# Two-layer cross-attention on one core: keys and values of all four batches prepared together, compact copies in memory

## What was changed

The loop over batches is gone. The host hands over the context a second time, transposed, so that no row has to be turned on PE. The keys of all four batches (616 columns) are projected together from the unscaled context; the row norms and the mask multiply them afterwards, on DVE (`key_chain`), and ACT and DVE split them (`key_hi`, `key_lo`). Nothing is copied into images on the engines: keys and values are stored compactly in memory (`keys_d`, `stacks_d`, `keys1_d`, `values_d`, `rest_d`, `values1_d`, `rest1_d`), and the loads put them in their places, with more and smaller DMAs; the zeros and ones between them are set once by POOL and DVE. The remainder group now takes the last 32 of the 154 keys, with the first six of them masked. The value projections stand among the maxima of tile 0 (`first`). Weights are loaded in another order. In the repeated step the order of all engines' lists differs in places (ACT: the second half of `x_hi` later, three of the four `y_sq` after `hidden`, two after `neg_max`; SP: image loads ahead of the stacks, output stores at the end; PE: the maxima's turn two chunks earlier), and a unit of layer-1 values multiplies the remainder by four 32 x 32 tiles where one 128 x 128 matmul stood.

```diff
+            def load_blocks0(f):
                 for j in range(4):
+                    row = bass.ds(batch_of(f) * P + 32 * j, 32)
+                    sp.dma_start(Kblk[32 * j:32 * j + 32, :, j * SK:(j + 1) * SK],
+                                 keys_d[row, 0:G0 * SK].rearrange("d (m k) -> d m k", m=G0)).then_inc(blk0_in, 16)
...
+            def store_stacks():
+                for j in range(4):
+                    sp.dma_start(stacks_d.rearrange("d (n j k) -> j d n k", j=4, k=SK)[j],
+                                 KT[32 * j:32 * j + 32, :, :, :, :].rearrange("d b q m k -> d (b q m) k")).then_inc(stacks_out, 16)
...
+            store_keys()
+            sp.wait_ge(pool_zero, 4)
+            sp.wait_ge(dve_ones, 2)
+            sp.wait_ge(keys_out, 16)
             load_blocks0(0)
+            store_stacks()
+            sp.wait_ge(stacks_out, 16 * 4)
             load_keys0(0)
+            sp.wait_ge(pre_act, PRE_ACT.upto(0, "wq3"))
+            sp.wait_ge(pre_dve, PRE_DVE.upto(0, "wq3"))
+            load_weight("w2")
+            sp.wait_ge(pre_pe, PRE_PE.upto(0, "vvr"))
+            store_values()
+            store_values1()
+            store_keys1()
+            sp.wait_ge(values_out, 16 * (B + 1))
             load_values0(0)
+            sp.wait_ge(values1_out, 16 * (B + 1))
+            sp.wait_ge(keys1_out, 16)
             load_image1(0)
+            sp.wait_ge(keys_rest_out, 16)
             step(0, None, None)
...
+            def key_chain(m):
+                src = pairs[K_PAIR[m]][:, :, 0:UNIT]
+                kf = KF[:, m % 2, :, :]
+                pe_done(f"k{m}")
+                dve.tensor_tensor(kf.rearrange("p (h b) k -> p h b k", h=2), src.rearrange("p h (b k) -> p h b k", b=2),
+                                  rmask.rearrange("p (h b) k -> p h b k", h=2), ALU.mult).then_inc(pre_dve, 1)
+                done(f"kt{m}")
+                dve.tensor_reduce(ksum[:, m % 2, :], kf, AX.X, ALU.add).then_inc(pre_dve, 1)
+                done(f"ks{m}")
+                dve.tensor_tensor(kmean[:, m % 2, :], ksum[:, m % 2, :], cntr[:, :], ALU.mult).then_inc(pre_dve, 1)
+                done(f"km{m}")
+                for b in range(B):
+                    ins = dve.scalar_tensor_tensor(kf[:, b, :], inv[:, b, :], kmean[:, m % 2, b:b + 1], kf[:, b, :],
+                                                   ALU.mult, ALU.add)
+                ins.then_inc(pre_dve, 1)
...
-            def values1_rest(b_, g):
+            def values1(b_, g):
...
-                pe.wait_ge(act_b, ACT_B.upto(b_, f"er{g}"))
-                pe.matmul(bank_o[:, :], V1r[:, g, :], Pr[:, 8 + g, :], start=True, stop=False)
-
-            def values1(b_, g):
                 pe.wait_ge(act_b, ACT_B.upto(b_, f"e{g}3"))
                 for j in range(4):
-                    ins = pe.matmul(bank_o[32 * j:32 * j + 32, :], V1[:, 4 * g + j, :], Pr[:, 4 * g + j, :],
-                                    start=False, stop=True)
+                    pe.matmul(bank_o[32 * j:32 * j + 32, :], V1[:, 4 * g + j, :], Pr[:, 4 * g + j, :],
+                              start=True, stop=False)
+                for j in range(4):
+                    rows = slice(32 * j, 32 * j + 32)
+                    ins = pe.matmul(bank_o[rows, :], V1r[rows, g, :], Pr[rows, 8 + g, :], start=False, stop=True)
                 ins.then_inc(pe_b, 1)
```

More of the change, by code:

```diff
@@ L656, in _, with weight_hi, small_hi @@
-            weight_hi_part(2)
-            started(act)
+            def weight_hi(n):
+                _, g, dst = BIG[n]
+                act.wait_ge(weight_in[n], 16)
+                for c in range(C):
+                    act.activation(dst(0, c), stage[n][:, c, :], ACT.Copy,
+                                   scale=WS if g is None else g[:, c:c + 1]).then_inc(pre_act, 1)
+            def small_hi(n):
+                act.wait_ge(small_in[n], 16)
+                act.activation(SMALL[n][1](0), stage_small[n], ACT.Copy, scale=WS).then_inc(pre_act, 1)
@@ L1195, in step @@
                 if a is not None:
+                    spread(a, 3)
+                if f is not None:
+                    maxima(f, 7)
+                    q_lo(f, 2)
+                if a is not None:
                     o_norm(a, 3)
+                if f is not None:
+                    for n in range(8, 10):
+                        maxima(f, n)
                 if b_ is not None:
@@ L1596, in step @@
                 if b_ is not None:
-                    for n in range(6, 8):
-                        max_unit1(b_, n)
+                    max_unit1(b_, 7)
+                if a is not None:
+                    scores(a, 3, 0)
+                if b_ is not None:
+                    max_unit1(b_, 8)
                 if f is not None:
@@ L1622, in step @@
                         max_unit1(b_, n)
-                if a is not None:
-                    for n in range(2):
-                        scores(a, 3, n)
-                if f is not None:
-                    max_unit(f, 1)
                 if a is not None:
@@ L1705, in step @@
                         project_out1(b_, n)
+                if f is not None:
+                    for n in range(13, 15):
+                        max_unit(f, n)
                 if a is not None:
+                    project_out(a, 2, 3)
                     project_out(a, 3, 0)
@@ L1727, in step @@
                 if b_ is not None:
-                    for n in range(2, 4):
-                        hidden(b_, 0, n)
+                    hidden(b_, 0, 0)
                 if f is not None:
```

1121 lines of the change are left out of this document (643 added, 478 removed).

## The computation

```python
def layer0(query, context, mask, Wq, Wk, Wv, Wo, g_q, g_c, g_out):     # 16 heads of 32
    q_norm, c_norm = rmsnorm(query, g_q), rmsnorm(context, g_c)
    Q, K, V = heads(q_norm @ Wq), heads(c_norm @ Wk), heads(c_norm @ Wv)
    scores = einsum('bhqd,bhkd->bhqk', Q, K) * hd ** -0.5
    attn = softmax(where(mask, scores, -inf))
    return rmsnorm(query + merge(attn @ V) @ Wo, g_out)

def layer1(X, context, W_q, W_k, W_v, W_o, w1, b1, w2, b2):            # 8 heads of 16, no mask
    ctx = softmax(heads(X @ W_q) @ heads(context @ W_k).T * 0.25) @ heads(context @ W_v)
    Y = X + merge(ctx) @ W_o
    return relu(Y @ w1.T + b1) @ w2.T + b2 + Y
```

## The kernel as it stood

| | us |
|---|---|
| median of 3 runs | 1602.92 (1602.77 to 1603.5) |
| the profiled execution | 1602.87 |
| its span, first to last instruction | 1600.8 |
| PE busy | 1426.4 (89%) |
| DVE busy | 1124.2 (70%) |
| ACT busy | 676.2 (42%) |
| POOL busy | 283.8 (18%) |
| chain that ended last: PE, DVE, issue | 66%, 14%, 12% |

### Profiler output for the unedited kernel

How to read it: one execution, slowest core, us unless ns; L and a number is a source line. 1 busy time by engine, 2 the same in 40 slices (tenths; PEclk the granted TensorE clock), 3 DMA queues, 4 the chain that set the end, 5 groups by cost and what they waited for, 6 DMA issues and landing times.

```text
span 1600.8 us, 26878 instructions
## 1 busy us (share of the span) xinstructions
PE 1426.4 (89%) x8208; PEld 599.3 (37%) x8208; DVE 1124.2 (70%) x2284; ACT 676.2 (42%) x1325; POOL 283.8 (18%) x292
## 2 busy tenths in 40 slices
PE   2554586999999999999999999999999999999967
PEld 2443222343434344343434343434343434343322
DVE  8886544777858686868686877777777868685634
ACT  2313242535354545454445444443535353543422
POOL 0000021212122222222212112121212122220201
PEclk9766787999999999999999999999999999999978
DMA  6224304040413323130505050505050504121010
GB/s 208 100 112 189 113 0 119 11 139 18 125 47 103 78 86 91 59 96 30 133 11 168 10 167 10 145 10 160 10 164 17 146 32 120 35 66 37 1 37 27
DMA packets 78140, 129.16 MB, mean 81 GB/s; under 512 B 11828, under 2 KB 44468, under 8 KB 75548
## 3 DMA queue, kind: packets, MB, share of 16 engines
q1 hardware_dynamic: 78108, 128.76, 27.1%
HBM read 52.91 MB, written 27.18 MB: 50 GB/s over the span
## 4 chain that ended last, share of the span: by engine, by line
PE 66%; DVE 14%; issue 12%; ACT 4%; DMA 2%; POOL 1%; DVEq 0%; ACTq 0%; SPq 0%; POOLq 0%
PE bank L1286 39%; PE bank L1384 4%; PE bank L1438 4%; PE bank L1422 3%; PE bank L1426 3%; PE bank L1408 3%; DVE DT L1033 3%; PE bank L1472 2%; DVE ybuf L1040 2%; DVE XS L1112 2%; PE bank L1455 1%; ACT Pr L698 1%; PE bank L1509 1%; DVE mx L1010 1%; PE bank L1435 1%
## 5 line engine op out<-in xcount | busy, mean ns | idle before, releaser
L1010 DVE TENSOR_REDUCE mx<-bank 128x2 f32<-128x308 f32 x512 | 228.5, 473 | 94.8 <-PE bank L1384 93.2
L1286 PE MATMUL bank<-AT,WQ 128*128 128x512 f16 x768 | 197.4, 383 | 3.1 <-POOL AT L587 2.8
L1286 PE MATMUL bank<-XS,W 128*128 128x512 f16 x768 | 187.6, 380 | 4.4 <-DVE XS L1112 4.3
L690 ACT ACTIVATE Pr<-bank 128x512 f32<-128x512 f32 x256 | 141.7, 604 | 117.1 <-PE bank L1408 115.9
L1286 PE MATMUL bank<-WO,AO 128*128 128x512 f16 x768 | 186.7, 383 | 4.6 <-POOL AO L591 4.5
L1286 PE MATMUL bank<-HS,W 128*128 128x512 f16 x768 | 179.6, 379 | 0.1
L591 POOL TENSOR_TENSOR AO<-ybuf,AO 128x512 f16<-128x512 f32 x64 | 81.3, 1290 | 378.1 <-ACT AO L704 378.1
L1384 PE MATMUL bank<-img,Qs 128*128 128x308 f16 x512 | 130.0, 301 | 11.1 <-DVE Qs L1004 5.1
L1075 DVE TENSOR_REDUCE mx<-bank 128x2 f32<-128x308 f32 x256 | 116.1, 476 | 30.0 <-PE bank L1472 24.2
L737 ACT ACTIVATE Pr<-bank 128x512 f32<-128x512 f32 x160 | 89.8, 594 | 68.1 <-PE bank L1494 55.5
L595 POOL TENSOR_TENSOR ry<-msy,mhalf 128x1 f32<-128x1 f32 x64 | 42.4, 671 | 405.0 <-DVE msy L1051 405.0
(11 more groups left out here) (185 smaller groups left out, 2187.5 us busy)
## 6 DMA issues: line engine op xcount, KB each, us to landing
Qst<-Qs SPq DMA_DIRECT2D x192, 128.0 KB, 8.0
xin<-x SPq DMA_DIRECT2D x16, 1024.0 KB, 5.4
xt_in<-xt SPq DMA_DIRECT2D x16, 1024.0 KB, 8.3
xres<-xin SPq DMA_DIRECT2D x16, 1024.0 KB, 4.6
out<-outb SPq DMA_DIRECT2D x64, 256.0 KB, 2.0
image<-img SPq DMA_DIRECT2D x4, 1656.0 KB, 5.4
Q1st<-Q1s SPq DMA_DIRECT2D x192, 32.0 KB, 1.8
image<-img SPq DMA_DIRECT2D x4, 884.0 KB, 3.5
```

The source lines that it names most:

```text
L690: act.activation(Pr[:, 4 * (g % 2) + j, :], ring_a[bank_a(f"s{g}{j}")][:, :], ACT.Exp).then_inc(act_a, 1)
L1010: dve.tensor_reduce(mx[:, s, 4 * m + 2 * half:4 * m + 2 * half + 2], ring_f[bank_f(f"m{n}")][:, 0:UNIT].rearrange("p (h k) -> p h k", h=2) ...
L1286: ins = pe.matmul(dst, lhs(p, c), rhs(q, c), start=c == 0 and n == 0, stop=c == chunks - 1 and n == len(PASSES) - 1)
```

## A guess before measuring

DVE's four-turn preparation was taken to bound the stretch before tile 0, PE the repeated step. Savings of 55.9 (prelude), 5 (crossings) and 3 (step order), 63.9 us off 1602.87, gave 1539 us; range 1505 to 1572.

## Measured

New time over old: 0.9622, so faster.

The changed kernel takes 1542.9 us (median of 4 runs, 1540.91 to 1545.01); the kernel before took 1603.21 us beside it (4 runs). The ratio is 0.9622, with a 95% interval of 0.9604 to 0.9641. The profiled execution took 1541.0 us, its span is 1539.3 us. The forecast was 1539.

The account below looks back on a forecast made before the run.

Parts of the forecast that it names:

- Part 1, keys in one pass: Before the first tile: all batches' keys together let tile 0's squares start at 54.3 instead of 150.97, 96.7 us earlier.
- Part 2, value projections: First tile: value projections between tile 0's maxima cost 14 us (8 to 25); maxima turned at 109.2.
- Part 3, SP's queue: Ahead of tile 0's stacks: SP's stores and image loads delay the scores to 144.5, leaving 55.9 us prelude gain.
- rival 1: The forecast itself: SP's queue decides when tile 0's attention starts, 1539 us; chance 0.50.
- rival 2: Start of tile 0: stores land fast, loads overlap and weights set the start near 118, about 1512 us; chance 0.15.
- Rival 3, short pieces: Value stores and image loads: short pieces cost twice (150 ns), 15 us more, 1554 us; chance 0.15.
- Part 4, the unit of values: Repeated step: four 32 x 32 matmuls for one full fp32 matmul change nothing, bound 0.1 us a step.
- Part 4, the order: Repeated step: new order of engine lists gives -0.25 us for each of 12 steps, -3 us; bounds -18 and +8.
- the two waits that the prediction named: Repeated step, second layer's second group: PE waits some 0.3 us each for the third score and for the values.
- Part 4, the crossings: Three long steps into another batch: smaller loads take back 5 of 7.2 us, between 0 and 7.
- the four block issues: Crossings: SP loads only 154 KB of blocks in four issues, ending before the maxima are negated.

Follow-up runs that it names:

- Experiment 2: Changed kernel with one matmul in place of the twelve of each value projection among tile 0's maxima, so values differ from the reference; 1532.41 us (one run).
- Experiment 1: Changed kernel with SP's copy of x, tile 1 loads and tile 0's query stack copies issued ahead of the value stores; 1517.79 us.
- experiment 9: Changed kernel with early SP stack copies and full remainder matmul (1508.7 us), plus PE's last-weight wait moved to the first product needing a weight; 1514.18 us.
- Experiment 6: Changed kernel with the layer-1 value unit as before: one full 128 x 128 remainder matmul in place of four 32 x 32 ones; 1535.55 us.
- experiment 5: Changed kernel with the copies of the negated maxima issued on SP ahead of the next batch's four block loads; 1548.14 us (one run).

## Looking back

### Why the prediction was right, and where it was wrong

**Part 1, keys in one pass: right.** Squares of tile 0 at 52.63, forecast 54.3. The masks were in DVE's hands at 16.15 and the low parts of wk ended at 20.90 (18.17 + 2.73), forecast 20.4. The first key group starts at 30.10, forecast 30.

**Part 2, value projections: right, a little too dear.** The stretch to the maxima's turn took 52.30 us, 11.4 more than the 40.9 of the kernel before, where 14 were taken. Experiment 2 measured 10 to 11 by taking them away. The granted clock of the stretch was 0.86, against 0.71 in the earlier trace rows, on the side that the forecast took.

**Part 3, SP's queue: right.** From the turn to the scores 33.64 us, forecast 35.3; from the copy of x to the scores 21.24 (138.57 - 117.33), forecast 21.8. Experiment 1 shows that it is SP's order, rival 1, and that rival 2's mechanism, the weights, stands right behind it at 113.4. The weights' wait would not have been the end of it either: experiment 9 took it away and gained nothing.

The three parts together gave 61.8 us where 55.9 were forecast: 1.7 from the keys, 2.6 from the value projections, 1.7 from SP.

**Rival 3, short pieces: not borne out.** The stretch that it priced at 15 us more, from the first store of values to the copy of x, took 16.4 us (100.92 to 117.33), where the forecast had 18.5 (104.2 to 122.7). The rows 60:62 and 62:64 of the table of stages are the first store of stacks, in pieces of 308 bytes: 86 and 96 GB/s, or 279 and 312 pieces a microsecond, at a share of 1.36 and 1.38 of 16 queues. Reckoned as in the earlier trace rows, that is 78 and 71 ns a piece, where the 1 KB pieces there took 75. The two differ in more than length: one is a store to the device's memory, the other a copy within the core. The Trainium skill (DMA: Bandwidth & Descriptors, Specifications) says that pieces under 512 bytes miss line rate. The trace agrees on the rate, 96 GB/s beside the 391 of the earlier trace rows; that a piece costs twice, which the prediction made of it, it does not show. The store had landed by 70.22, when SP's loads read it, ten us sooner than the forecast's 80, and was hidden as forecast.

**Part 4, the unit of values: this step failed.** It was put at no change, with a bound of 0.1 us a step, because both forms of the remainder take 1.06 us in the pipe. In the table of four corners the new unit costs 0.32 us a step in the new order, and that is PE's busy time (82.16 against 81.81). What makes the four small matmuls dearer there than their 1.06 us was not tried. In the old order the unit costs 1.22 us: there the full matmul could be issued ahead of the last exponentials, and without it PE waits for them. The prediction had counted on some such wait in the new order, 0.3 us; the trace lists none there.

**Part 4, the order: this step failed.** It was put at -0.25 us a step, because only 0.6 to 0.8 of the 1.5 us of idle time were to be left. PE's idle time in a plain step was 1.50 us before and is 1.49 after. Of the two waits that the prediction named, neither is among those that the trace lists in 632.31:715.96; one that it did not name is, PE's maxima waiting for DVE to read the ones before:

```profile
PE pair L1560 <- DVE mx L1122: 0.4, 1, 0.4
```

With the unit as before the order is worth nothing, and with the new unit it gives back 0.9 of the 1.22 us. Unit and order together make the step 0.33 us longer where it was to be 0.25 shorter, 4.6 us over 14 steps. The last stretch, for which nothing was reckoned, grew by 1.9 us. Experiment 6 shows it as the unit again: without it the stretch is 1.9 us shorter than before.

**Part 4, the crossings: near in size, half wrong in cause.** 3.55 of 7.2 us came back, forecast 5 with bounds of 0 and 7. The prediction read one wait for the negated maxima. Its own show more: in the three long steps PE's busy time is 84.53, 83.18 and 83.02 against 81.82, at granted clocks of 0.96 and 0.98, together 5.3 of the 7.2 us. After the change one crossing step still shows this (463.63:548.66, busy 83.64 at 0.98) and the other long one waits instead (1050.88:1136.04, 85.16 with 82.22 busy). That the four block issues end about when the maxima are negated was right, and experiment 5 shows that they must stay there. That moving the loads of keys and values ahead of the stacks "costs nothing" was not: in the steps with these loads the negated maxima land 2.2 to 3.6 us later than in a plain one, and PE waits 0.32 and 1.45 us at the end of two of them.

**The sum** came within 4 us of the median because the stretch up to tile 0's scores gave 5.9 us more than forecast and everything behind it 8.3 us less. The 8 us off behind it that were forecast came out as 0.3 us more, and that with 3.0 us off the first step of attention, which the prediction had not reckoned. That the two misses nearly cancel is luck.

### What to carry to other kernels

A step that is moved is priced by what its queue holds behind it: 25 of the 33.6 us in which the changed kernel's PE stood idle were the order of one DMA queue, and four load issues moved behind a copy cost 5 us, in good part through the output stores behind them. Instructions that take as long as the one they replace can still be dearer, if the old one had its operands earlier and filled a wait. Before the wait that the trace names is taken away, look what the next instruction on that path waits for: here it was ACT, itself waiting for a store to land, and nothing was gained.

### What was not expected of the hardware

A short gap on PE can cost more than itself: after 1.5 us of waiting in the crossing of experiment 5 the granted clock was 0.50 to 0.89 for the next three samples of 2 us, and the step was 3.35 us longer than a plain one, 1.5 of them in PE's busy time (83.70 us in 379.71:466.71, against 82.16). It does not follow every gap. In the changed kernel a wait of 1.45 us at 1136.04 was followed by a step of 83.72 us, and one of 0.32 us at 463.63 by a step of 85.03 at a clock of 0.98. What decides it stays open.

Stores in pieces of 308 bytes took 71 to 78 ns for a piece, copies of 1 KB 75 ns.
